# Attention output bias added by GpSimd to the source tile instead of the residual, and three smaller moves around it

## The chip, the cores and the metric

One NeuronCore of a Trainium2 chip runs the whole program. The metric is the device time of one execution in microseconds (us).

## The reference, cut to what matters

The input is src, 16 sequences of 512 tokens with 256 features, float32. An attention block with its own MLP comes first, then a second MLP with ternary weights:

```python
def attention(x):                       # x is the source, 16 heads of 16
    q, k, v = split(layer_norm(x, g1, be1) @ qkv_w + qkv_b)
    qf, kf = elu(q) + 1, elu(k) + 1
    kv, z = einsum('bhnd,bhne->bhde', kf, v), sum(kf)
    y = (qf @ kv) / max(qf . z, 1e-6)
    x1 = x + (y @ out_w + out_b)        # the residual and the bias of this change
    return x1 + gelu(layer_norm(x1, g2, be2) @ w1 + b1) @ w2 + b2
x = norm(src + attention(src))
x = norm(x + relu(x @ sign1(W1).T + b1) @ sign2(W2).T + b2)
```

## The kernel before, in words

The work goes in two stages over the same 16 sequences, which the kernel numbers 0 to 15. Each sequence lies as 128 partitions by 4 token tiles by 256 features. The first stage is the attention. Its output x goes to DRAM (`x_dram`). The second stage loads it again and does both MLPs, with a hardware loop over steps 1 to 13. This change touches that stage only at its edges.

The attention stage is written out: every engine has a function `attention_step(i)` (SP, GpSimd, ScalarE, VectorE, TensorE) that is called for i from 0 to 15, and each engine runs its own instructions in that order. The engines are tied together by counting semaphores. Products are float32 made of three passes over high and low parts: a tile T is kept as T_h, rounded by ScalarE, and T_l = T - T_h, made by VectorE.

In step i the following happens around the change.

- SP (line 328) stores x of sequence i-2 once `xb_done` says so, writes the block-transposed normalised source of i+1 to DRAM (`xhat_blocks`) and reads it back turned in four transfers, and then loads the source of i+3 into one of the 5 slots of `src_sb`. Then, behind the loop, x_in (sequence 0) is loaded for the second stage.
- GpSimd (line 471) computes the moments of source i+2 (`src_moments`), then in `scale` (line 301) the power -1/2 (rstd, line 306) and nmr (line 308). Then `add_bias(i-1)` (line 433) adds the bias row to the whole residual tile x_sb in place, once VectorE has finished it (`x_done`), and tells SP by `xb_done`. In steps 3 to 10 `low_piece` (its subtraction, line 452) follows, a low part of the MLP weights.
- ScalarE (line 618) normalises the source of i+1 (xhat), moves v, makes the exponentials, and at the end of a step makes the high part of the turned source (xT_h, line 578). In step 2 and 3 it first rounds a weight matrix (`high_w1`, `high_w2`), in steps 4 to 11 it sums absolute values of a weight.
- VectorE (line 873) does, in this order: key tile 0 (line 804), the second `divide` of step i-1 (line 853, y_sb), key tile 1, the two block transposes of the source i+1 (`blocks_of`, line 256), key tiles 2 and 3 with the key features (line 809), the low part of y (line 788), the statistics of source i+2 (line 774) with their first level (lines 283 and 284, pair and dif), query features 0 (line 816), the state scaling (`kv_state`: lines 824, 830 and 834), query features 1, the low part of the turned source (xT_l, line 870), the residual of i-1 (x_sb, line 798, in two halves), and the denominators and the first divide. Step 12 has the thresholds of the ternary weights (lines 993 to 998) ahead of xT_l.
- TensorE (line 1302) does the four key and value tiles, the transposes of y, the query product, the state product, the output projection of i-1 and the numerators. Key tile 1 waits for x_done of i-1 (it reuses the bank), tiles 2 and 3 for k0 and k1, the transposes of y for `y_done`.
- `shift_w1` (line 1389) multiplies the LayerNorm offset into w1, one column at a time, in two halves: 16 passes behind the state product of step 0, 16 ahead of that of step 1. `shift_b1` (line 978) on VectorE adds each half to b1.

The order on VectorE that the change works on is this:

```python
k_tile(i, 0)
divide(i - 1, 1)
k_tile(i, 1)
src_blocks_of(i + 1)
k_tile(i, 2)
```

Of the kernel before, what the change touches and what calls it, by code (L numbers as in the profile page):

```python
# [18 lines left out]
P = 128  # L19
# [39 lines left out]
def build(nc, src, qkv_w, out_w, w1, w2, fw1, fw2, cols_in, rows_in, const_in, out):  # L59
# [6 lines left out]
    with ExitStack() as whole:  # L66
# [185 lines left out]
        def blocks_of(source, result):  # L252


            for c in range(C):
                last = nc.vector.transpose(result.rearrange("p (j c t r) -> p c t j r", c=C, t=T, r=Q)[:, c],
                                           source[:, :, c * P:(c + 1) * P].rearrange("p t (j s) -> p t j s", s=Q))
            return last
# [58 lines left out]
        def _(sp):  # L317
# [10 lines left out]
            def attention_step(i):  # L328
# [5 lines left out]
                if i >= 2:  # L334
                    store_x(i - 2)
# [6 lines left out]
                if i < S - 3:  # L342
                    if i >= RING - 3:
                        sp.wait_ge(x_done, 2 * (i + 4 - RING))
                    load_src(i + 3)

# [4 lines left out]
            def store_x(i):  # L351

                sp.wait_ge(xb_done, i + 1)
# [54 lines left out]
            store_x(S - 2)  # L408
# [14 lines left out]
        def _(pool):  # L423
# [9 lines left out]
            def add_bias(i):  # L433


                pool.wait_ge(x_done, 2 * (i + 1))
                nc.gpsimd.tensor_tensor(x_sb[:], x_sb[:],
# [33 lines left out]
            def attention_step(i):  # L471
# [3 lines left out]
                if i >= 1:  # L475
                    if i == 1:
                        pool.wait_ge(s_rows_out, 16)
                    add_bias(i - 1)
# [8 lines left out]
            add_bias(S - 3)  # L487


            def mlp_step(i, back, front, ahead):  # L490
                if front:

                    if not back:
                        pool.wait_ge(kvz_done, 2 * C * S)
# [12 lines left out]
                if back and front:  # L507
                    add_ffn_bias(i)
                elif not back:
                    add_bias(S - 2)  # L510
                    add_bias(S - 1)
# [257 lines left out]
        def _(dve):  # L769
# [21 lines left out]
            def residual(i):  # L791

                for h in range(2):
                    dve.wait_ge(o_mm, 2 * i + h + 1)
                    if h == 0 and i >= 1:
                        dve.wait_ge(s_stored, 16 * i)
# [23 lines left out]
            def kv_state(i):  # L820
# [8 lines left out]
                for c in range(C):  # L829
                    nc.vector.tensor_scalar(kvz[:, c, P:KW], mask[:, P:KW], st[:, c, GB:GB + 1], None,  # L830
                                            ALU.mult).then_inc(kvz_done, 1)
# [27 lines left out]
            def src_blocks_of(j):  # L859

                dve.wait_ge(xhat_done, T * (j + 1))
                if exists(j, DIRECT + 1):
                    dve.wait_ge(s_blocks0, 16 * (j - DIRECT))
                blocks_of(xhat, src_blocks).then_inc(blocks0_done, 1)
# [8 lines left out]
            def attention_step(i, spare1=None, spare2=None, spare3=None, spare0=None):  # L873
# [12 lines left out]
                if exists(i, 1):  # L886
                    divide(i - 1, 1)
                k_tile(i, 1)
                if exists(i, DIRECT - 1) and ahead:
                    src_blocks_of(i + 1)  # L890
# [87 lines left out]
            def shift_b1(half):  # L978

                dve.wait_ge(b1_mm, half + 1)  # L980
                dve.wait_ge(s_mm, half + 1)
                part = slice(half * M // 2, (half + 1) * M // 2)
                nc.vector.tensor_tensor(b1c[:, part], (pS if half else pA)[:, SIDE:SIDE + M][:, part],
                                        cols[:, COL_B1:COL_B1 + M][:, part], ALU.add).then_inc(b1c_done, 1)
# [70 lines left out]
            shift_b1(0)  # L1055
            attention_step(1, lambda: scale_w1(0), lambda: scale_w1(1), lambda: shift_b1(1))
# [217 lines left out]
        def _(pe):  # L1274
# [27 lines left out]
            def attention_step(i, before_state=None, behind_state=None):  # L1302
# [45 lines left out]
                pe.wait_ge(kvz_done, 2 * C * (i + 1))  # L1348
# [40 lines left out]
            def shift_w1(half):  # L1389
# [3 lines left out]
                for m in range(half * M // 2, (half + 1) * M // 2):  # L1393
                    for c in range(C):
                        mm = nc.tensor.matmul((pS if half else pA)[:, SIDE + m:SIDE + m + 1], w1_raw[:, c, m * P:(m + 1) * P],
# [8 lines left out]
            attention_step(0, behind_state=lambda: shift_w1(0))  # L1404
            pe.wait_ge(wsplit, 2 * C + 2)
            attention_step(1, before_state=lambda: shift_w1(1), behind_state=lambda: pe.wait_ge(b1c_done, 1))
            attention_step(2, before_state=lambda: pe.wait_ge(b1c_done, 2))
            for i in range(3, LIMITS):
# [198 lines left out]
```

## Time and profile before

| | us |
|---|---|
| median of 3 runs (861.57 to 861.83) | 861.57 |
| the profiled execution | 861.18 |
| its span, first to last instruction | 859.4 |
| granted TensorE clock over the span, share of 2.4 GHz | 0.997 |

The span is what the profile shows. The attention stage takes the first 258 us of it, 14 to 17 us a step. Times in the rows below are microseconds from the start of the span. In a row of the order of time stand the start, the length, the engine, the line of the kernel, the operation, output and inputs, and xN for the number of instructions merged into the row; in brackets comes the idle time of the engine ahead of it and what ended it. PE is TensorE's matmul, PEld its weight load, DVE is VectorE, ACT ScalarE, POOL GpSimd, and SPq the DMA issues of SP. Buffer numbers are left out of names, so w_raw is also the space in which the source is turned.

### The profile page before, as it was taken

To read this page: it belongs to the slowest core of one execution; us is meant where nothing else is said; L and a number is where in the kernel's file an instruction comes from. 1 tells how busy PE (TensorE), PEld (TensorE's weight loads), DVE (VectorE), ACT (ScalarE), POOL (GpSimd) and SP (SyncE) were. 2 spreads that over 40 slices of the span, in tenths; PEclk is the share of its full clock that TensorE was granted. 3 is DMA by queue.
4 is the path that set the end of the run, shared out by engine and by line. 5 is a ranking of instruction groups with operands and counts; after the bars stand their busy time and mean duration, and the time that the engine had idled before them with its cause. 6 is when DMAs were issued, how large, how long until landed. Compare 5 with 4: busy or idle time off the path is not lost.

```text
span 859.4 us, 17035 instructions
## 1 busy us (share of the span) xinstructions
PE 849.3 (99%) x5853; PEld 736.3 (86%) x5853; DVE 725.4 (84%) x1762; ACT 526.2 (61%) x933; POOL 279.7 (33%) x286
## 2 busy tenths in 40 slices
PE   9999999999999999999999999999999999999997
PEld 7888888888888788988889888888988889888896
DVE  7889899999978798887878878788887878878776
ACT  4667667676665747475574846657475574845724
POOL 1032344533324414324053240424314152240421
PEclk9999999999999999999999999999999999999999
DMA  9224334343412122314222252322323223152201
GB/s 325 81 99 162 134 137 158 118 146 133 172 50 74 50 74 74 123 64 156 76 95 100 70 161 78 103 98 73 134 77 131 97 74 122 49 171 73 74 26 49
DMA packets 45690, 91.56 MB, mean 107 GB/s; under 512 B 4944, under 2 KB 29392, under 8 KB 45648
## 3 DMA queue, kind: packets, MB, share of 16 engines
q1 hardware_dynamic: 45232, 90.20, 30.7%
q10 hardware_dynamic: 416, 0.80, 0.3%
q8 instruction: 26, 0.43, 0.2%
q14 instruction: 16, 0.13, 0.0%
HBM read 52.71 MB, written 38.27 MB: 106 GB/s over the span
## 4 chain that ended last, share of the span: by engine, by line
PE 88%; DVE 5%; DMA 3%; ACT 2%; issue 1%; SPq 0%; POOL 0%; POOLq 0%; DVEq 0%; ACTq 0%
PE pH L1289 33%; PE pO L1440 14%; PE pO L1482 13%; PE pH L1462 13%; PE pO L1445 7%; PE pO L1289 2%; PE pT L1279 2%; PE pH L1357 2%; PE pT L1357 1%; DMA xhat_blocks<-w_raw 1%; DMA w_raw<-xhat_blocks 1%; PE pO L1329 1%; DVE xT_l L870 1%; DVE x_sb L798 1%; DVE uT_l L1192 0%
## 5 line engine op out<-in xcount | busy, mean ns | idle before, releaser
L306 POOL TENSOR_TENSOR rstd<-veps,half 128x4 f32<-128x4 f32 x62 | 74.7, 1204 | 396.0 <-DVE veps L299 394.3
L1440 PE MATMUL pO<-w_hl,hT_h 128*128 128x512 f32 x512 | 132.5, 395 | 0.0
L1066 DVE TENSOR_TENSOR hT_l<-pH,hT_h 128x512 fp32r<-128x512 f32 x128 | 87.0, 690 | 47.7 <-ACT hT_h L687 47.2
L682 ACT ACTIVATE pH<-pH,b1c 128x512 f32<-128x512 f32 x128 | 84.7, 662 | 51.4 <-PE pH L1289 44.1
L1440 PEld LDWEIGHTS pO<-w_hl,hT_h 128*128 128x128 f32 x512 | 91.5, 188 | 17.0
L732 ACT ACTIVATE u_sb<-pH,cols 128x512 f32<-128x512 f32 x128 | 86.9, 690 | 24.1 <-PE pH L1462 24.1
L1192 DVE TENSOR_TENSOR uT_l<-u_sb,uT_h 128x512 fp32r<-128x512 f32 x128 | 88.5, 693 | 6.0 <-ACT uT_h L736 1.8
L699 ACT ACTIVATE x1T_h<-x 128x512 fp32r<-128x512 f32 x28 | 16.2, 624 | 112.8 <-DMA x<-x_blocks 112.8
L1289 PE MATMUL pH<-x1T_h,w_h 128*128 128x512 f32 x256 | 79.3, 391 | 0.2 <-DVE x_sb L798 0.2
L687 ACT ACTIVATE hT_h<-pH 128x512 fp32r<-128x512 f32 x128 | 76.6, 599 | 4.0
L1289 PE MATMUL pH<-x1T_l,w_h 128*128 128x512 f32 x256 | 79.0, 390 | 0.0
L1462 PE MATMUL pH<-x2T_h,fq 128*128 128x512 f32 x256 | 78.7, 391 | 0.2 <-ACT x2T_h L556 0.2
L1289 PE MATMUL pH<-x1T_h,w_l 128*128 128x512 f32 x256 | 78.9, 389 | 0.0
L1462 PE MATMUL pH<-x2T_l,fq 128*128 128x512 f32 x256 | 78.5, 390 | 0.0
L1445 PEld LDWEIGHTS pO<-w_hl,hT_l 128*128 128x128 f32 x512 | 68.0, 188 | 5.6
L1482 PE MATMUL pO<-fq,uT_h 128*128 128x256 f32 (+1 forms) x511 | 69.8, 277 | 0.1
L1445 PE MATMUL pO<-w_hl,hT_l 128*128 128x256 f32 x512 | 68.8, 277 | 0.0
L1482 PE MATMUL pO<-fq,uT_l 128*128 128x256 f32 x496 | 66.3, 276 | 0.0
L1482 PEld LDWEIGHTS pO<-fq,uT_h 128*128 128x128 f32 x511 | 64.6, 188 | 1.7 <-DVE uT_h L1187 0.3
L1482 PEld LDWEIGHTS pO<-fq,uT_l 128*128 128x128 f32 x496 | 60.8, 188 | 0.0
L1462 PEld LDWEIGHTS pH<-x2T_h,fq 128*128 128x128 f32 x256 | 47.5, 188 | 11.3 <-DVE hT_l L1066 0.9
L1289 PEld LDWEIGHTS pH<-x1T_l,w_h 128*128 128x128 f32 x256 | 48.0, 188 | 10.4 <-DVE x1T_l L788 0.4
(171 smaller groups left out, 1834.3 us busy)
## 6 DMA issues: line engine op xcount, KB each, us to landing
x_blocks<-blocks SPq DMA_DIRECT2D x28, 512.0 KB, 2.6
src_sb<-src_dram SPq DMA_DIRECT2D x16, 512.0 KB, 4.3
x_dram<-x_sb SPq DMA_DIRECT2D x16, 512.0 KB, 2.7
x_in<-x_dram SPq DMA_DIRECT2D x16, 512.0 KB, 3.6
r_sb<-src_dram SPq DMA_DIRECT2D x16, 512.0 KB, 3.3
out_dram<-o_sb SPq DMA_DIRECT2D x15, 512.0 KB, 3.3
x<-x_blocks SPq DMA_DIRECT2D x56, 128.0 KB, 2.9
x_turned<-x_blocks SPq DMA_DIRECT2D x56, 128.0 KB, 3.0
```

The lines of the kernel that those rows point to most:

```text
L306: nc.gpsimd.tensor_tensor(rstd[n][:], veps[n][:], half4[:], ALU.pow).then_inc(scale_done[n], 1)
L682: nc.scalar.activation(pH[:, m % 4], pH[:, m % 4], ACT.Gelu, bias=b1c[:, m:m + 1]).then_inc(g_done, 1)
L687: nc.scalar.activation(hT[0][:, m], pH[:, m % 4], ACT.Copy).then_inc(hh_done, 1)
L732: nc.scalar.activation(u_sb[:, m], pH[:, m % 4], ACT.Relu, bias=cols[:, COL_FB1 + m:COL_FB1 + m + 1]).then_inc(u_done, 1)
L1066: nc.vector.tensor_tensor(hT[1][:, m], pH[:, m % 4], hT[0][:, m].bitcast(F32), ALU.subtract).then_inc(hl_done, 1)
L1192: nc.vector.tensor_tensor(uT[1][:, m], u_sb[:, m], uT[0][:, m].bitcast(F32), ALU.subtract).then_inc(ul_done, 1)
L1289: mm = nc.tensor.matmul(out_ap, lhs(a, w, c), rhs(a, w, c), start=n == 0 and c == 0, stop=n == 2 and c == chunks - 1)
L1357: mm = nc.tensor.matmul((pQ if t < 2 else pT)[:, t % 2, c * D:c * D + KW], qf[:, c, t * P:(t + 1) * P], kvz[:, c], start=True, stop=True)
L1440: return nc.tensor.matmul(pO[:, t % 2], hT[0][:, m, t * P:(t + 1) * P], w2_hl[:, m], start=m == 0, stop=m == M - 1)
L1445: nc.tensor.matmul(pO[:, t % 2, 0:D], hT[1][:, m, t * P:(t + 1) * P], w2_hl[:, m, 0:D], start=False, stop=False)
L1462: mm = nc.tensor.matmul(pH[:, m % 4], fq1[:, c, m * P:(m + 1) * P], x2T[a][:, c], start=a == 0 and c == 0, stop=a == 1 and c == C - 1)
L1482: return nc.tensor.matmul(bank[:, columns], uT[a][:, m, t * P:(t + 1) * P], fq2[:, m, columns], start=a == 0 and m == 0, stop=a == 1 and m ...
```

## The change

Five things are altered.

1. `add_bias(i)` of GpSimd now adds the bias row to the source of sequence i in its slot of `src_sb`, behind `scale` of step i (so after the statistics and the normalisation of that source are done), and no longer to x_sb. VectorE's residual waits for it (`xb_done`), TensorE and ScalarE do not. The last two adds stand behind the first scaling of the second stage.
2. The store of x waits for `x_done` alone. In a step of SP it stands last, as store_x(i-1), behind the turned reads and the load of a source.
3. VectorE's two block transposes are split: one behind key tile 0, one behind key tile 1, and the divide that stood between these tiles comes behind both.
4. `shift_w1` and `shift_b1` are no longer divided in halves: all 32 passes stand behind the state product of step 0, and one VectorE instruction adds the result.
5. The state scaling of the z columns is one instruction for both chunks instead of two.

```diff
         def blocks_of(source, result, chunks=range(C)):
-            for c in range(C):
+            for c in chunks:
@@ SP
                     load_src(2)
-                if i >= 2:
-                    store_x(i - 2)
                 if turns:
...
                     load_src(i + 3)
+                if i >= 1:
+                    store_x(i - 1)
...
             def store_x(i):
-                sp.wait_ge(xb_done, i + 1)
+                sp.wait_ge(x_done, 2 * (i + 1))
                 sp.dma_start(rows_of(x_dram, i), x_sb[:]).then_inc(s_stored, 16)
...
             load_x(1)
-            store_x(S - 2)
             store_x(S - 1)
@@ GpSimd
             def add_bias(i):
-                pool.wait_ge(x_done, 2 * (i + 1))
-                nc.gpsimd.tensor_tensor(x_sb[:], x_sb[:],
+                slot = src_sb[:, i % RING]
+                pool.wait_ge(stats_done[LN_SRC], T * (i + 1))
+                pool.wait_ge(xhat_done, T * (i + 1))
+                nc.gpsimd.tensor_tensor(slot, slot,
                                         row_out[:].rearrange("p (o d) -> p o d", o=1).broadcast_to([P, T, D]),
                                         ALU.add).then_inc(xb_done, 1)
...
                 scale(pool, LN_SRC, i + 2)
-                if i >= 1:
-                    if i == 1:
-                        pool.wait_ge(s_rows_out, 16)
-                    add_bias(i - 1)
+                if i == 0:
+                    pool.wait_ge(s_rows_out, 16)
+                add_bias(i)
...
             scale(pool, LN_X, 0)
-            add_bias(S - 3)
+            add_bias(S - 2)
+            add_bias(S - 1)
...
-                        pool.wait_ge(kvz_done, 2 * C * S)
+                        pool.wait_ge(kvz_done, (C + 1) * S)
...
-                elif not back:
-                    add_bias(S - 2)
-                    add_bias(S - 1)
@@ VectorE
                     dve.wait_ge(o_mm, 2 * i + h + 1)
-                    if h == 0 and i >= 1:
-                        dve.wait_ge(s_stored, 16 * i)
+                    if h == 0:
+                        dve.wait_ge(xb_done, i + 1)
+                        if i >= 1:
+                            dve.wait_ge(s_stored, 16 * i)
...
-                for c in range(C):
-                    nc.vector.tensor_scalar(kvz[:, c, P:KW], mask[:, P:KW], st[:, c, GB:GB + 1], None,
-                                            ALU.mult).then_inc(kvz_done, 1)
+                nc.vector.tensor_tensor(kvz[:, :, P:KW], mask[:, P:KW].rearrange("p (o n) -> p o n", o=1)
+                                        .broadcast_to([P, C, HC]), st[:, :, GB:GB + 1].broadcast_to([P, C, HC]),
+                                        ALU.mult).then_inc(kvz_done, 1)
...
-            def src_blocks_of(j):
-                dve.wait_ge(xhat_done, T * (j + 1))
-                if exists(j, DIRECT + 1):
-                    dve.wait_ge(s_blocks0, 16 * (j - DIRECT))
-                blocks_of(xhat, src_blocks).then_inc(blocks0_done, 1)
+            def src_blocks_of(j, c):
+                if c == 0:
+                    dve.wait_ge(xhat_done, T * (j + 1))
+                    if exists(j, DIRECT + 1):
+                        dve.wait_ge(s_blocks0, 16 * (j - DIRECT))
+                last = blocks_of(xhat, src_blocks, (c,))
+                if c == C - 1:
+                    last.then_inc(blocks0_done, 1)
...
-                if exists(i, 1):
+                if late:
+                    src_blocks_of(i + 1, 0)
+                elif exists(i, 1):
                     divide(i - 1, 1)
                 k_tile(i, 1)
-                if exists(i, DIRECT - 1) and ahead:
-                    src_blocks_of(i + 1)
+                if late:
+                    src_blocks_of(i + 1, 1)
+                    divide(i - 1, 1)
...
-            def shift_b1(half):
-                dve.wait_ge(b1_mm, half + 1)
-                dve.wait_ge(s_mm, half + 1)
-                part = slice(half * M // 2, (half + 1) * M // 2)
-                nc.vector.tensor_tensor(b1c[:, part], (pS if half else pA)[:, SIDE:SIDE + M][:, part],
-                                        cols[:, COL_B1:COL_B1 + M][:, part], ALU.add).then_inc(b1c_done, 1)
+            def shift_b1():
+                dve.wait_ge(b1_mm, 1)
+                nc.vector.tensor_tensor(b1c[:], pA[:, SIDE:SIDE + M], cols[:, COL_B1:COL_B1 + M],
+                                        ALU.add).then_inc(b1c_done, 1)
...
-            shift_b1(0)
-            attention_step(1, lambda: scale_w1(0), lambda: scale_w1(1), lambda: shift_b1(1))
+            shift_b1()
+            attention_step(1, lambda: scale_w1(0), lambda: scale_w1(1))
@@ TensorE
-                pe.wait_ge(kvz_done, 2 * C * (i + 1))
+                pe.wait_ge(kvz_done, (C + 1) * (i + 1))
...
-            attention_step(0, behind_state=lambda: shift_w1(0))
+            attention_step(0, behind_state=shift_w1)
             pe.wait_ge(wsplit, 2 * C + 2)
-            attention_step(1, before_state=lambda: shift_w1(1), behind_state=lambda: pe.wait_ge(b1c_done, 1))
-            attention_step(2, before_state=lambda: pe.wait_ge(b1c_done, 2))
-            for i in range(3, LIMITS):
+            attention_step(1, behind_state=lambda: pe.wait_ge(b1c_done, 1))
+            for i in range(2, LIMITS):
                 attention_step(i)
```

## Rows read from the trace of the kernel before

**Rows 1.** The page's busy time of each engine

```profile
PE 849.3 (99%) x5853; PEld 736.3 (86%) x5853; DVE 725.4 (84%) x1762; ACT 526.2 (61%) x933; POOL 279.7 (33%) x286
```

**Rows 2.** TensorE in order of time: first key matmuls of steps 2, 9, 10, 15

```profile
46.14 0.70 PE L1289 MATMUL pH<-wqkv_h,xT_h 128*128 128x512 f32 x2
...
152.36 0.71 PE L1289 MATMUL pH<-wqkv_h,xT_h 128*128 128x512 f32 x2
...
167.13 0.71 PE L1289 MATMUL pH<-wqkv_h,xT_h 128*128 128x512 f32 x2
...
242.10 0.70 PE L1289 MATMUL pH<-wqkv_h,xT_h 128*128 128x512 f32 x2
```

**Rows 3.** VectorE and SP in order of time, step 5

```profile
94.42 0.68 DVE L853 TENSOR_TENSOR y_sb<-pT,rden 128x512 f32<-128x512 f32 x1
...
95.03 0.36 SPq L354 DMA_DIRECT2D x_dram<-x_sb  x1
...
95.35 1.30 DVE L256 STREAM_TRANSPOSE w_raw<-xhat 128x512 f32<-128x512 f32 x2
...
96.67 0.32 SPq L338 DMA_DIRECT2D xhat_blocks<-w_raw  x1
...
100.91 1.75 SPq L341 DMA_DIRECT2D w_raw<-xhat_blocks  x4
...
103.06 0.37 DVE L830 TENSOR_SCALAR kvz<-mask,pO 128x8 f32<-128x8 f32 x2
```

**Rows 4.** DMA by queue, 97 to 98 us: packets, MB, share of 16 engines

```profile
q8 instruction: 1, 0.02, 5.8%
```

**Rows 5.** VectorE in order of time, steps 4 and 9

```profile
86.27 0.16 DVE L284 TENSOR_TENSOR dif<-bn 128x4 f32<-128x4 f32 x1
...
90.04 1.29 DVE L870 TENSOR_TENSOR xT_l<-w_raw,xT_h 128x512 fp32r<-128x512 f32 x2 [1.14 <-ACT xT_h L578]
...
162.52 0.16 DVE L284 TENSOR_TENSOR dif<-bn 128x4 f32<-128x4 f32 x1
...
165.06 1.28 DVE L870 TENSOR_TENSOR xT_l<-w_raw,xT_h 128x512 fp32r<-128x512 f32 x2
```

**Rows 6.** SP and VectorE in order of time, steps 13 and 14

```profile
222.02 0.35 SPq L367 DMA_DIRECT2D x_in<-x_dram  x1
...
234.04 0.74 DVE L774 BATCH_NORM_STATS2 bn<-x_in 128x6 f32<-128x256 f32 x2
```

**Rows 7.** TensorE in order of time, steps 0 and 1

```profile
24.66 1.58 PE L1279 MATMUL pT<-ident,xhat 128*128 128x128 f32 x8 [1.07 <-ACT xhat L562]
...
38.22 1.84 PE L1395 MATMUL pO<-cols,w_raw 128*128 128x1 f32 x16
```

**Rows 8.** Windows of TensorE: stretch, its length, PE busy, granted clock, DMA, GB/s

```profile
25.00:29.00 4.00, 4.00 (x23) 0.57 0.21 84
```

**Rows 9.** Lines L283 and L437, all instructions: ns min/median/max

```profile
L283 DVE TENSOR_TENSOR pair<-bn x62: 156/168/1149, 5.7 to 840.3; 128x8 f32<-128x8 f32 x62
...
L437 POOL TENSOR_TENSOR x_sb<-x_sb,row_out x16: 2382/2398/2409, 45.5 to 274.4; 128x1024 f32<-128x1024 f32 x16
```

**Rows 10.** GpSimd and VectorE in order of time, steps 9 and an MLP step

```profile
165.17 1.23 POOL L308 TENSOR_TENSOR nmr<-nmean,rstd 128x4 f32<-128x4 f32 x1
...
324.41 2.40 POOL L502 TENSOR_TENSOR r_sb<-r_sb,row_b 128x1024 f32<-128x1024 f32 x1 [0.16 <-POOL r_sb L499]
...
326.41 0.43 DVE L283 TENSOR_TENSOR pair<-bn 128x8 f32<-128x8 f32 x1
```

**Rows 11.** GpSimd's nmr and VectorE's xT_l in order of time, steps 2 and 12

```profile
58.94 0.20 POOL L308 TENSOR_TENSOR nmr<-nmean,rstd 128x4 f32<-128x4 f32 x1
...
59.33 1.29 DVE L870 TENSOR_TENSOR xT_l<-w_raw,xT_h 128x512 fp32r<-128x512 f32 x2 [0.42 <-ACT xT_h L578]
...
210.44 0.20 POOL L308 TENSOR_TENSOR nmr<-nmean,rstd 128x4 f32<-128x4 f32 x1
...
210.92 1.29 DVE L870 TENSOR_TENSOR xT_l<-w_raw,xT_h 128x512 fp32r<-128x512 f32 x2
```

More of the change, by code:

```diff
@@ L250, in last_high, with blocks_of @@
             return (uh_act, m // 2 + 1) if m % 2 == 0 else (uh_done, M * (S - 1) + m // 2 + 1)
-        def blocks_of(source, result):
-            for c in range(C):
+        def blocks_of(source, result, chunks=range(C)):
+            for c in chunks:
                 last = nc.vector.transpose(result.rearrange("p (j c t r) -> p c t j r", c=C, t=T, r=Q)[:, c],
@@ L1387, in _, with shift_w1 @@
             pe.wait_ge(wsplit, 2 * C)
-            def shift_w1(half):
+            def shift_w1():
                 pe.wait_ge(bq_done, 2 * C)
                 pe.wait_ge(s_w1, 16)
-                for m in range(half * M // 2, (half + 1) * M // 2):
+                for m in range(M):
                     for c in range(C):
-                        mm = nc.tensor.matmul((pS if half else pA)[:, SIDE + m:SIDE + m + 1], w1_raw[:, c, m * P:(m + 1) * P],
+                        mm = nc.tensor.matmul(pA[:, SIDE + m:SIDE + m + 1], w1_raw[:, c, m * P:(m + 1) * P],
                                               cols[:, COL_BE2 + c:COL_BE2 + c + 1], start=c == 0, stop=c == C - 1)
```

## The prediction, on record before the changed kernel was run

> **What bounds the kernel now.** I read the engine shares first: TensorE is busy for 99% of the span, VectorE for 84%, GpSimd for 33% [rows 1]. A share over two stages says little, so the second view is the order of time. The MLP stage behind about 258 us is one unbroken run of matmuls in the chain that ended last, and the change leaves its inner loop alone. What can move lies in the 16 attention steps.
>
> There I take as a step's start the first key matmul. An undisturbed step lasts 167.13 - 152.36 = 14.77 us, and in it the chain names TensorE alone. From step 2 (46.14) to step 15 (242.10) are 13 steps, 195.96 us, against 13 x 14.77 = 192.01. So TensorE loses **3.95 us** to waits in this stretch [rows 2]. The starts between, of the kind shown, put it in steps 3 and 4 (0.22 each), 5, 6 and 7 (0.95, 0.94, 0.50), 12 (0.98) and 13 (0.31); step 14 gives 0.15 back. Each pays for what came late in the step before it.
>
> What these waits are is to be read from step 5. The turned source goes from VectorE's block transposes (95.35, for 1.30) out to DRAM (96.67) and back (100.91), through ScalarE's high part to VectorE's low part xT_l (L870), then through the residual to the key tile that frees TensorE, and round to the next transposes. That write landed after 4.24 us; its usual time is 2.6. The x store was issued 1.64 us ahead of it, and a packet of instruction queue 8 ran in 97 to 98, busy for 5.8% of 16 engines for 1 us, 0.93 us of one DMA engine [rows 3, 4]. In step 4 the read back was late instead, and xT_l began 90.04 - 86.27 = 3.77 us behind the last level-0 moment (call that moment T). In an undisturbed step it begins at 165.06 - 162.52, T + 2.5. The loss of the following step is about the delay beyond T + 2.8: TensorE has 0.3 us of slack and no more [rows 5].
>
> **The change part by part.**
>
> Source turned in halves. The divide that stood ahead of key tile 1 (0.68, in order behind it 0.65) moves behind the second transposes, so the write is issued **0.65 us earlier** against the key tiles [rows 3]. The divide itself ends some 1.3 us later. Who waits for it is TensorE's transposes of y, 2.75 us of matmuls behind the tile that k0 frees; the divide then ends 0.65 + 0.42 + 0.65 + 0.65 = 2.4 behind k0. It stays covered by 0.35 us. If that cover went, TensorE would lose at most 1.0 a step.
>
> Stores. Each store leaves behind the turned reads and the next source load, at x_done, so it is issued 1.64 + 2.40 (the add it no longer waits for) - 0.65 = 3.4 us ahead of the next step's write instead of 1.64, and lands in 2.7, before it. On the SP queue nothing urgent stands behind its wait, with one exception. The load of x_in (222.02) now stands behind the store that waits for residual 11 or 12, and moves to between 214 and 228.3; with some 4 us to land it is there by 232.5. Its first reader is at 234.0 [rows 6]. Zero, with up to 1.0 if the transfers pile up before the last turned write.
>
> With 0.65 us of lead and the store out of the way the four long chains of steps 4, 5, 6 and 11 come back to T + 3.1, 3.1, 2.3 and 3.1 if the delay by the instruction packet stays whole, and to about T + 2.4 if only the packet's own 0.93 is left of it. Without any new wait this removes 3.2 of the 3.95 us; the other 0.75 comes from steps 2, 3 and 12, which are late by ScalarE's weight pass and by the thresholds and not by the transfer.
>
> State scaling. Two instructions of 0.23 (0.37 together) become one of some 0.2 over 16 columns [rows 3]. It lies ahead of the last query features, in VectorE's order; TensorE is paced elsewhere. I count it once, at the last attention step, where x_sb ends the wait: **-0.15**.
>
> Bias shift undivided. Step 1 loses 16 passes of one column, from 38.22 for 1.84 us, 0.16 of it beside the next product: 1.68 on TensorE's path, or 0.105 a pass. Step 0 gains them behind its own 16. There TensorE sat idle for 1.07 us before 24.66, waiting for xhat, so from 23.59. The 16 more passes end at 23.59 + 1.68 - 0.16 = 25.1, 0.4 late. Net **-1.3 us** [rows 7, 8]. Right behind this stretch the granted clock averaged 0.57 from 25 to 29 us, so it stood for most of it at the 1.2 GHz level, 4 x 0.43 = 1.7 us of full rate lost. With the idle gap filled by thin passes it may stay at the upper level (-1.7) or fall for somewhat longer (+1.0). The nearest row is this one, with thin passes ahead of the drop, so I take no difference and keep both ends.
>
> Bias by GpSimd. VectorE's new wait in the residual is for an add made a whole step before; the last two adds move from the MLP's head to the idle time ahead of it, off any path (the one pair of 1.15 us goes there, covered by TensorE's products). The place of the others decides. The add of 2.40 us leaves its old place, where VectorE was reading PSUM, and goes **right behind nmr** (the second of the two scaling operations of LayerNorm). What VectorE does there is xT_l, two inputs in SBUF. The rows show such a pair in collision. VectorE's pair, 0.17 us by its median, takes 0.43 from 326.41 and ends at 326.84; GpSimd's add of our size (ours takes 2.40 by its median) ends at 326.81. That comes back in each MLP step, and once in full: its maximum is 1.15. The other way round, nmr takes 1.23 instead of 0.20 when xT_l has begun 0.11 ahead of it, and ends with it [rows 5, 9, 10]. So whoever begins first keeps the other out to its end.
>
> By the Trainium skill (SBUF — State Buffer, Who interferes with whom) a VectorE instruction with two SBUF inputs contends with a GpSimd instruction that reads SBUF, and the later one waits until the first is done. The rows agree for pair and for nmr; no row shows an add against xT_l itself, and by the rule it would come out as in the sum below, without it as in the first rival.
>
> Where is xT_l late enough? The add can start at nmr's end, T + 2.85. In undisturbed steps xT_l goes first, nmr waits as it does now, and the add then runs beside instructions that read PSUM: free. In step 2 nmr ends at 59.14 and xT_l starts at 59.33, held by ScalarE, which passes over a weight first; step 3 is alike, 0.20 apart. In step 12 it is 210.64 and 210.92, less 0.15 from the state scaling, held by three thresholds [rows 11]. None of this moves with the transfer. There the add wins by 0.1 to 0.2 us, and xT_l starts when it ends: 59.14 + 2.40 = 61.54 instead of 59.33, **+2.2**; again +2.2; and +2.1: together **+6.5**, with no slack to take it up. Ends: 0, and 2.4 each.
>
> Step 4 is the open one: T + 3.12 if the read stays as late as it was, above 2.85. Its source load and instruction packet stay beside it; steps 5 and 11 lose a store. I take step 4 as blocked, **+2.4** (T + 5.25 less 2.8), 5 and 11 as free; the ends are none and all three.
>
> Sum: -3.2 - 1.3 - 0.15 + 6.5 + 2.4 = **+4.25**. The profiled execution took 861.18 us (859.4 of span), 0.39 below the median of 861.57. 861.18 + 4.25 = 865.4.
>
> **The rivals.** (A) **No collision**, faster: the add slips behind xT_l, or yields. For it: two of the three margins are 0.2 us, and 13 steps of 16 are harmless. Against: the rows of pair. The 3.2 go and nothing comes: 861.18 - 3.2 - 1.3 - 0.15 = 856.5. It decides if xT_l begins before the add in steps 2, 3 and 12. Chance 0.28. (B) **Three collisions and no more**, the packets' delays shrinking to their own 0.93: 865.4 - 2.4 = 863.0, no measurable change. Chance 0.20. (C) **More of them**: steps 5 and 11 too (+2.4 each), or GpSimd's weight piece of 1.3 us, queued right behind the add in steps 3 to 10, keeps VectorE out as well: 866.7 to 871. For it: VectorE's two xT_l kept nmr out back to back. Chance 0.20.
>
> **How the numbers follow.** Forecast 865.4 with chance 0.32; A 0.28, B 0.20, C 0.20. A measurement of this kernel can tell about 0.2%, 1.7 us, from no change, so faster is A, 0.28; same is B, 0.20; slower is the forecast and C, 0.52. Both signs hold much. The range goes from 855.5 (A) to 869.0, leaving out A with the clock kept and the far end of C. The forecast's own range, by the clock and the stall sizes, is 863.3 to 867.
>
> **What would show it.** xT_l beginning or ending right behind the end of a 2.4 us add in steps 2, 3 and 12, and the next step 2.4 us over 14.77; nowhere else, or in step 4 besides, confirms the forecast. All steps at 14.8 means A. The 16 passes gone from step 1, with step 2's start 1.3 us earlier, confirms the shift. Write times of 2.6 in all steps would say that the store made the delays. Wrong would be a TensorE wait on y, a late x_in, or a low clock that lasts past 30 us.

## The result, and the profile after

The change makes the kernel slower. Four runs of it took 870.83, 871.80, 871.84 and 879.03 us (median 871.82); four of the kernel before on the same chip took 861.57 to 863.09 (median 861.70). The ratio is 1.0129 [1.0084, 1.0174]. The prediction said 865.4 and slower, with a range up to 869.0: the sign came out, the size did not. The profiled execution took 871.80 us, with a span of 870.0, against 859.4: **+10.6 us** to be explained.

The first two rows of the page of after answer to [rows 1]. TensorE has 4.1 us more of busy time, VectorE 7.2, and the span has grown by more than either.

```profile
span 870.0 us, 17031 instructions
...
PE 853.4 (98%) x5853; PEld 739.2 (85%) x5853; DVE 732.6 (84%) x1745; ACT 525.5 (60%) x933; POOL 282.6 (32%) x286
```

TensorE in order of time, kernel after, answers to [rows 2]: the first key matmuls of steps 1 to 5, 10 and 11.

```profile
30.82 1.04 PE L1293 MATMUL pH<-wqkv_h,xT_h 128*128 128x512 f32 x2
46.84 0.70 PE L1293 MATMUL pH<-wqkv_h,xT_h 128*128 128x512 f32 x2
61.46 0.72 PE L1293 MATMUL pH<-wqkv_h,xT_h 128*128 128x512 f32 x2
78.37 0.71 PE L1293 MATMUL pH<-wqkv_h,xT_h 128*128 128x512 f32 x2
97.33 0.71 PE L1293 MATMUL pH<-wqkv_h,xT_h 128*128 128x512 f32 x2
...
174.84 0.71 PE L1293 MATMUL pH<-wqkv_h,xT_h 128*128 128x512 f32 x2
189.46 0.72 PE L1293 MATMUL pH<-wqkv_h,xT_h 128*128 128x512 f32 x2
```

A difference of two such starts is the length of a step. All of them, worked out in this way for five kernels (the others are described below; 13 undisturbed steps are 190.06 us at 14.62 and 192.01 at 14.77):

| step | before | after | low_apart | gated_again | kvz_only |
|---|---|---|---|---|---|
| 1 | 17.11 | 16.02 | 15.68 | 15.66 | 17.16 |
| 2 | 14.76 | 14.62 | 14.62 | 14.73 | 14.63 |
| 3 | 14.99 | **16.91** | **16.88** | 14.92 | 15.03 |
| 4 | 14.99 | **18.96** | **16.89** | 14.99 | 15.00 |
| 5 | 15.72 | 14.61 | **16.88** | 14.97 | 15.71 |
| 6 | 15.71 | **19.01** | **16.90** | 14.88 | 15.70 |
| 7 | 15.27 | 14.62 | 14.69 | 14.61 | 15.37 |
| 8 to 10 | 14.78, 14.77, 14.77 | 14.62, 14.65, 14.62 | 14.72, 14.69, 14.69 | 14.69, 14.60, 14.64 | 14.64, 14.62, 14.64 |
| 11 | 14.75 | **16.82** | **16.68** | 14.63 | 15.48 |
| 12 | 15.75 | 14.73 | 14.83 | 14.75 | 15.40 |
| 13 | 15.08 | **17.00** | **16.89** | 14.88 | 14.97 |
| 14 | 14.62 | 14.63 | 14.60 | 14.60 | 14.59 |
| start of step 2 | 46.14 | 46.84 | 44.86 | 44.49 | 46.30 |

In after eight of the 13 steps from 2 on are within 0.11 us of 14.62, and five are far over it: by 2.29, 4.34, 4.39, 2.20 and 2.38, together 15.60. Each of the five pays for a VectorE xT_l (now L873) that ended late because the moved add (L438) kept VectorE out in the step before. GpSimd and VectorE in order of time, kernel after, steps 2, 3, 5, 6, 10 and 12, answer to [rows 5, 11]:

```profile
59.56 0.20 POOL L308 TENSOR_TENSOR nmr<-nmean,rstd 128x4 f32<-128x4 f32 x1
59.71 2.39 POOL L438 TENSOR_TENSOR src_sb<-src_sb,row_out 128x1024 f32<-128x1024 f32 x1
60.04 3.21 DVE L873 TENSOR_TENSOR xT_l<-w_raw,xT_h 128x512 fp32r<-128x512 f32 x2 [0.57 <-ACT xT_h L576]
...
76.63 2.36 POOL L438 TENSOR_TENSOR src_sb<-src_sb,row_out 128x1024 f32<-128x1024 f32 x1
76.95 4.26 DVE L873 TENSOR_TENSOR xT_l<-w_raw,xT_h 128x512 fp32r<-128x512 f32 x2 [0.57 <-ACT xT_h L576]
78.95 1.71 POOL L453 TENSOR_TENSOR w_l<-w_scaled,w_h 128x512 fp32r<-128x512 f32 x1
...
107.48 0.16 DVE L284 TENSOR_TENSOR dif<-bn 128x4 f32<-128x4 f32 x1
110.20 2.38 POOL L438 TENSOR_TENSOR src_sb<-src_sb,row_out 128x1024 f32<-128x1024 f32 x1
112.52 1.72 POOL L453 TENSOR_TENSOR w_l<-w_scaled,w_h 128x512 fp32r<-128x512 f32 x1
113.04 1.75 DVE L873 TENSOR_TENSOR xT_l<-w_raw,xT_h 128x512 fp32r<-128x512 f32 x1
...
128.88 1.28 DVE L873 TENSOR_TENSOR xT_l<-w_raw,xT_h 128x512 fp32r<-128x512 f32 x2
129.57 2.85 POOL L438 TENSOR_TENSOR src_sb<-src_sb,row_out 128x1024 f32<-128x1024 f32 x1
...
187.71 2.91 POOL L438 TENSOR_TENSOR src_sb<-src_sb,row_out 128x1024 f32<-128x1024 f32 x1
188.29 2.87 DVE L873 TENSOR_TENSOR xT_l<-w_raw,xT_h 128x512 fp32r<-128x512 f32 x1
190.56 1.74 POOL L453 TENSOR_TENSOR w_hl<-w_raw,w_hl 128x512 fp32r<-128x512 f32 x1
...
219.16 2.37 POOL L438 TENSOR_TENSOR src_sb<-src_sb,row_out 128x1024 f32<-128x1024 f32 x1
219.27 2.29 DVE L1002 TENSOR_SCALAR thr<-thr 128x2 f32<-128x2 f32 x1
```

What to look for is who waits. In step 2 the add is under way when xT_l comes 0.33 us behind it; the two xT_l instructions last 3.21 instead of 1.29 and end at 63.25, 1.15 behind the add. In step 3 the low weight piece (L453) is queued right behind the add: it takes 1.71 instead of 1.30, and the pair of xT_l 4.26. Step 5 shows the turns: the add ends at 112.58, the first xT_l goes, the piece takes its turn at about 112.9 (it ends at 114.24 and needs 1.30), and the second xT_l, at 113.04, ends at 114.79, 0.55 behind the piece. In step 10 the add slips in between the two xT_l. In step 6 xT_l came first, and the add is the one that waits (2.85). In step 12 it is not xT_l that the add keeps out but the last of the three thresholds ahead of it, an operation on two columns with one input: 2.29 instead of 0.17. It ends with the add, and xT_l starts behind it, at 221.59.

A second row explains why two of the five cost over 4 us. TensorE by windows, kernel after (stretch, length, PE busy, granted clock, DMA, GB/s), around the start and in step 4:

```profile
24.00:25.00 1.00, 1.00 (x10) 0.85 1.07 418
25.00:28.00 3.00, 3.00 (x15) 0.50 0.20 80
28.00:31.00 3.00, 3.00 (x16) 0.50 0.00 0
31.00:32.00 1.00, 1.00 (x5) 0.74 0.00 0
...
79.00:80.00 1.00, 0.54 (x3) 1.00 0.00 0
80.00:81.00 1.00, 0.00 (x0) 1.00 0.00 0
...
82.00:83.00 1.00, 0.54 (x2) 0.86 0.00 0
83.00:84.00 1.00, 1.00 (x4) 0.50 0.72 295
84.00:85.00 1.00, 1.00 (x4) 0.50 0.59 238
85.00:86.00 1.00, 1.00 (x4) 0.50 0.00 0
86.00:87.00 1.00, 1.00 (x6) 0.93 0.00 0
```

TensorE stood idle for 1.72 us and, after a few matmuls, for another 0.47, and then ran at the 1.2 GHz level from 82.7 to 86.1: 0.14 + 3 x 0.5 + 0.07 = 1.71 us of full rate. The same happens in step 6, from 116.9 to 120.3. So the 4.3 us come in three pieces: 2.3 for the add, 1.05 because xT_l ends that much later behind a doubled block (T + 7.30 in step 3 and T + 7.31 in step 5, against T + 6.25 in step 2, T being VectorE's dif), and 1.0 that is left for the clock. That this last piece is the clock's, two kernels below show: their doubled steps are 3.3 us over where it stays up and 4.3 where it falls.

The start answers to [rows 7, 8]. The 32 thin passes run from 21.57 to 25.7, and the clock is at its lower level from 24.7 to 31.5 (0.3 + 6 + 0.5 = 6.8 us), where before it was so for 3.5 us of the stretch from 24 to 35. Step 2 starts at 46.84, **0.70 later** than before instead of 1.3 earlier.

The account of the span: collisions +15.60, other excess +0.14 against 3.95 before, the undisturbed step 13 x (14.62 - 14.77) = -1.95, the start +0.70, and the last steps and the second stage +0.06 (270.14 - 252.64 = 17.50 against 16.65, and 599.86 behind it against 600.65). 15.60 + 0.14 - 3.95 - 1.95 + 0.70 + 0.06 = 10.6.

The 0.06 hides two larger terms. The last step is 0.85 longer, because the turned read of step 14 landed late (ScalarE's xT_h begins 5.6 us behind the read's issue instead of 4.4); in six of the 14 profiled executions the last step is 17.3 to 17.6 us and in the others 16.2 to 16.7, kvz_only among the long ones, so it need not come from the change. The second stage is 0.8 shorter, and that does come with the change: 599.8 to 600.1 us in all twelve kernels without an add at the head of that stage, 600.6 and 600.7 in the two that have one, before and kvz_only. There the add (274.42 to 276.81) held VectorE's first pair; no pair of after is longer than 0.37. VectorE in order of time, kernel before:

```profile
275.69 1.15 DVE L283 TENSOR_TENSOR pair<-bn 128x8 f32<-128x8 f32 x1
```

### The profile page after: what moved, and what is told of

Its sections match the earlier page's. It is cut to its first block, busy times and chain, and to the rows that moved or that the text cites. A ratio compares the mean times of both kernels' runs of the same rounds, so it can differ in the third digit from the quotient of the medians.

```text
span 870.0 us, 17031 instructions
## 1 busy us (share of the span) xinstructions
PE 853.4 (98%) x5853; PEld 739.2 (85%) x5853; DVE 732.6 (84%) x1745; ACT 525.5 (60%) x933; POOL 282.6 (32%) x286
## 4 chain that ended last, share of the span: by engine, by line
PE 86%; DVE 6%; DMA 3%; ACT 2%; issue 1%; SPq 0%; POOL 0%; POOLq 0%; DVEq 0%; ACTq 0%
PE pH L1293 33%; PE pO L1443 14%; PE pO L1485 13%; PE pH L1465 13%; PE pO L1448 7%; PE pO L1293 2%; PE pT L1283 2%; DVE xT_l L873 1%; PE pT L1361 1%; PE pH L1361 1%; DMA xhat_blocks<-w_raw 1%; DMA w_raw<-xhat_blocks 1%; DVE x_sb L798 1%; PE pO L1333 1%; DVE uT_l L1196 1%
## 5 line engine op out<-in xcount | busy, mean ns | idle before, releaser
L697 ACT ACTIVATE x1T_h<-x 128x512 fp32r<-128x512 f32 x28 | 16.2, 625 | 113.5 <-DMA x<-x_blocks 113.5
L581 ACT ACTIVATE v_sb<-pH 128x256 f32<-128x256 f32 x64 | 24.6, 384 | 59.0 <-PE pH L1293 58.8
```

Source lines behind the costliest of these rows:

```text
L581: nc.scalar.activation(v_sb[:, t].rearrange("p c g n -> p (c g) n")[:, :, 0:GB], pKV[:, 1 - t % 2, D:2 * D].rearrange("p (c n) -> p c n", ...
```

## The experiments

Kernels of one group ran on one chip beside runs of the kernel before, whose median is given with the group.

**Group 1, beside the kernel before at 863.90 us (13 runs): is it the add, and what doubles it?**

*gated* is the changed kernel with one wait more: the add waits until xT_l of the same step is through.

```diff
                 pool.wait_ge(xhat_done, T * (i + 1))
+                pool.wait_ge(xl_done, 2 * min(i + 2, S))
                 nc.gpsimd.tensor_tensor(slot, slot,
```

> The changed kernel, with one more wait ahead of GpSimd's add: it starts only when VectorE has finished the low part of the turned source (xT_l) of the same step. Theory (the add and xT_l keep each other out): no xT_l lasts over 1.3 us, the five late steps of the changed kernel (3, 4, 6, 11 and 13, together 15.6 us over 14.62) fall back to 14.6 to 15.0, and the time comes to 855.5 to 858. Rival (the loss is from the divide put behind the second transposes, or from the stores): the late steps stay late and the time stays above 868.

Measured: 857.52 us (855.38 to 858.88), 0.9907 [0.987, 0.9944] of before, 14 us under the changed kernel's 871.82. VectorE and GpSimd in order of time, kernel gated, step 3: the add waits for 1.75 us (the profile names ScalarE's xhat as its releaser; xT_l had ended at 76.85), and nobody pays.

```profile
75.56 1.29 DVE L874 TENSOR_TENSOR xT_l<-w_raw,xT_h 128x512 fp32r<-128x512 f32 x2 [0.56 <-ACT xT_h L577]
...
77.03 2.41 POOL L439 TENSOR_TENSOR src_sb<-src_sb,row_out 128x1024 f32<-128x1024 f32 x1 [1.75 <-ACT xhat L561]
79.40 1.28 POOL L454 TENSOR_TENSOR w_l<-w_scaled,w_h 128x512 fp32r<-128x512 f32 x1
```

No step from 2 on is over 15.92 us now, and the 15.6 us of collisions are gone. The place of the add, not the add, was the cost.

*low_apart* leaves the add where the change put it and holds back the low weight piece alone.

```diff
                 pool.wait_ge(w_hi, k // 4 + 1)
+                pool.wait_ge(xl_done, 2 * (k + 3 + 2))
```

> The changed kernel, with GpSimd's low pieces of the weights (steps 3 to 10) waiting for xT_l of their step; the add stays where it is. Theory (a low piece queued right behind the add keeps VectorE out a second time, the second half of the loss in steps 4 and 6): these two steps come down from 19.0 to about 17.0 us, steps 3, 11 and 13 stay at 16.8 to 17.0, and the time is 867.5 to 868.5. Rival (the double loss in steps 4 and 6 comes from a late transfer): they stay at 19 and the time at 871 to 872.

Measured: 869.60 us (866.30 to 874.79, 10 runs), 1.0068 [1.0042, 1.0093]. Every collision costs 2.1 to 2.3 now (the table, six of them), xT_l takes 3.19 in step 3 instead of 4.26, no step is at 19.0, and the clock stays at its upper level behind each. So the queued piece made the two 4.3 us steps: through its own turn, and the low clock came only with the longer idle stretch that it makes. The total falls by less than the single steps, since step 4 collided here too.

*shift_halves* is the changed kernel with `shift_w1` and `shift_b1` in halves again, as before; the diff is the reverse of that part.

> The changed kernel with the bias shift divided in halves again, 16 thin passes in step 0 and 16 in step 1. Theory (32 thin passes in a row are followed by twice as long a stretch at the 1.2 GHz level, which costs 1.8 us in step 0 against 1.1 saved in step 1): the granted clock is low for some 3 us and not for 7, step 1 starts at 29.0 instead of 30.8 and step 2 at 46.1 instead of 46.8; the time falls by 0.7 us, to about 871. Rival (the low stretch belongs to the place in the program and not to the passes): clock low for 7 us as in the changed kernel, and no gain or a loss of 1.

Measured: 875.09 us (872.76 to 875.65), 1.0111 [1.0074, 1.0147]: no faster than the changed kernel (1.0129). The clock stood at 1.00 from 24 to 35 us in its profiled execution. The next group shows why that is no proof.

*add_moved* is the kernel before with the add alone moved (its waits and the store's with it).

> The kernel before with the add alone moved: on the source slot right behind the scaling, the residual waiting for it, the store waiting for x_done in its old place on SP. Transposes, divide, state scaling and bias shift stay as before. Theory (the place of the add costs, and the earlier transfer of the halves only shields from it): collisions in steps 2, 3 and 12 as in the changed kernel and in more of the steps with a late transfer (4, 5, 11), so the time is 870 to 880. Rival (the loss comes from the halves and the late divide): 860 to 863.

Measured: 877.38 us (873.86 to 882.01), 1.0132 [1.0090, 1.0174]. The add by itself makes the whole loss, and more. Its steps give the three sizes a second time, over 14.76: 2.2 to 2.5 (steps 3, 10 and 13, single), 3.3 (steps 4 and 5, doubled, clock at 1.00 throughout), 4.3 (steps 6 and 11, doubled, with the clock at 0.58 from 119 to 123 us in step 6). shift_halves has the same pair within one execution: steps 5 and 11 are 3.3 and 3.4 over 14.62 with the clock up, steps 4 and 6 are 4.3 over with 3.5 us of low clock each. The fall comes in some of the doubled steps and not in others with as long a wait. TensorE by windows, kernel add_moved, one of either:

```profile
80.00:85.00 5.00, 2.88 (x11) 1.00 0.16 65
...
115.00:119.00 4.00, 2.33 (x12) 1.00 0.00 0
119.00:123.00 4.00, 3.54 (x10) 0.58 0.32 131
```

**Group 2, beside the kernel before at 862.92 us (11 runs): by what does the add block, and what are the other parts worth?**

*write_only* is low_apart with six memsets in the add's place, behind nmr, that only write SBUF. The bias is left out of the computation.

```diff
+                for n in range(5):
...
+                    nc.gpsimd.memset(idle_sb[:], 0.5).then_inc(idle_done, 1)
+                pool.wait_ge(idle_done, 5 * i + 5)
+                nc.gpsimd.memset(idle_sb[:], 0.25).then_inc(xb_done, 1)
-                nc.gpsimd.tensor_tensor(slot, slot,
...
```

> The changed kernel with GpSimd's low pieces behind xT_l (as in low_apart) and, in the add's place, six memsets of 512 columns of an unused tile: about as long on GpSimd, but they read nothing from SBUF. The bias of the output projection is left out of the result. Theory (VectorE's second SBUF input meets GpSimd's reads): no xT_l over 1.3 us although memsets run beside it, steps 14.6 to 15.0, time 855 to 860. Rival (any long GpSimd instruction there holds VectorE up): xT_l waits for the running memset to end, up to 0.5 us each, or for all of them, 2.2 us, and the time is 862 to 870.

Measured: 857.45 us (855.93 to 858.76), 0.9943 [0.9923, 0.9962]. GpSimd and VectorE in order of time, kernel write_only, step 2:

```profile
57.89 2.86 POOL L443 MEMSET idle_sb<- 128x512 f32 x5
60.81 0.53 POOL L445 MEMSET idle_sb<- 128x512 f32 x1
...
58.24 1.29 DVE L879 TENSOR_TENSOR xT_l<-w_raw,xT_h 128x512 fp32r<-128x512 f32 x2 [0.56 <-ACT xT_h L582]
```

and step 12:

```profile
205.48 2.86 POOL L443 MEMSET idle_sb<- 128x512 f32 x5
...
205.37 0.66 DVE L1006 TENSOR_SCALAR thr_neg<-thr 128x2 f32<-128x2 f32 x1
206.06 0.55 DVE L1008 TENSOR_SCALAR thr<-thr 128x2 f32<-128x2 f32 x1
```

xT_l starts and ends inside 3.4 us of GpSimd writes and takes its usual 1.29. For xT_l it is not a busy GpSimd that holds VectorE out, but one that reads. The Trainium skill (SBUF — State Buffer, Who interferes with whom) says that a VectorE instruction with two SBUF inputs contends with a GpSimd instruction that reads SBUF and not with one that only writes it; these rows and those of step 2 above agree with both halves. It also says (SBUF — State Buffer, SBUF: two separate sides) that whoever starts first gets the shared pair of ports "for the whole instruction": the rows agree, and show besides that a whole instruction is one of the pair of xT_l, so that GpSimd can come in between.

In step 12 a write is enough. Two thresholds, from SBUF to SBUF, take 0.66 and 0.55 beside the memsets instead of 0.2 and 0.17, and end within 0.03 us of the ends of the first and the second memset (206.01 and 206.59). xT_l comes at T + 3.85, and step 13 is 15.73 us, the one step of this kernel from 2 on over 15.0. So the freedom of xT_l beside writes does not hold for every VectorE instruction.

*gated_again* (the same code as gated), *gated_halves* (gated with the shift in halves) and *gated_whole* (gated with both block transposes behind key tile 1 and the divide ahead of it, as before).

> The same kernel as gated, for the comparison within one call with the three that follow: 856 to 858.5, ratio 0.991 to 0.995 to the kernel before.

> gated with the bias shift divided in halves again. Theory now (the granted clock behind the thin passes differs from run to run; what the undivided shift saves is the 1.3 us of thin passes that fill an idle gap): 1.3 us slower than gated_again, in all profiles step 1 starts some 0.4 earlier and step 2 some 0.9 to 1.3 later at the same clock. Rival (more thin passes bring a longer low clock, as the first profile of the changed kernel has it): 0.7 us faster than gated_again.

> gated with the transposes whole again and the divide ahead of key tile 1, as before. Theory (the halves give the transfer 0.65 us of lead, worth something only where it is late): in steps with an instruction packet on the way (4, 5, 10 or 11) xT_l starts 0.65 us later, each of the following steps is 0.3 to 0.7 us longer, and the time is 1 to 3 us over gated_again. Rival (removing the store from ahead of the write already mends the late transfers): no difference, within 0.5 us.

Measured: 857.24 (855.28 to 858.41), 857.34 (856.45 to 858.19) and 856.62 us (855.73 to 857.86); ratios 0.9938 [0.9921, 0.9954], 0.9939 [0.9924, 0.9953] and 0.9927 [0.9912, 0.9942]. Neither the undivided shift nor the halves of the turned source can be told from nothing, and the 1 to 3 us that I had expected of undoing the halves did not come. Two executions of the same code settle the clock. TensorE by windows, first kernel gated, then gated_again:

```profile
24.00:35.00 11.00, 11.00 (x56) 0.69 0.20 75
```

```profile
24.00:35.00 11.00, 10.36 (x67) 1.00 0.20 74
```

The same 32 passes are followed by 6.8 us of low clock in one execution (11 x 0.31 = 3.4 us of rate lost) and by none in the other; the kernel before and kvz_only have 0.84, add_moved with 16 passes 0.69. Dividing the shift does not decide it, and the theory behind shift_halves falls. At equal clock the undivided shift is worth less than the 1.3 us predicted. From the start of step 0 to that of step 2 it takes 32.1 to 32.2 us undivided against 33.0 divided at a clock of 1.00, 33.0 against 33.8 to 33.9 at 0.84, and 34.5 to 34.6 against 34.9 at 0.69. The kernels with 32 passes (eight of them) show 1.00 three times, 0.84 twice and 0.69 three times; the six with 16 passes show 1.00 once, 0.84 four times and 0.69 once.

**Group 3, beside the kernel before at 862.21 us (19 runs): single parts.**

*kvz_only* is the kernel before with the state scaling in one instruction; *moved_gated* is add_moved with the wait of gated; *gated_store_old* is gated with the store of x back in its old place in SP's order; *gated_aside* is gated with ScalarE's weight work behind the high part of the turned source instead of ahead of it.

```diff
                 q_part(i)
-                if aside:
-                    aside()
                 if exists(i, DIRECT - 1):
                     split_src(i + 1)
...
+                if aside:
+                    aside()
```

> The kernel before with the state scaling as one instruction, nothing else. Theory (the last query features stand behind the scaling on VectorE and end the wait of the numerators, so each attention step is 0.15 us shorter): undisturbed steps 14.62 instead of 14.77 us, the time 1.5 to 2 us lower, ratio about 0.998. Rival (TensorE's products alone set 14.77): undisturbed steps stay at 14.77 and the time within 0.3 us.

> add_moved with GpSimd's add waiting for xT_l: the kernel before with the add alone moved, and free of the collision. Theory (only the collision made the move dear): back from 877 to the kernel before or slightly under it, 860 to 863, undisturbed steps 14.75, late steps where a transfer is late. Rival (the add on the source costs something by itself, in the residual's new wait): over 865.

> gated with the store of x in its old place on SP, at the head of a step (its wait is x_done). Theory (an instruction packet on one DMA engine makes a transfer late, with or without a store beside it): write and read times as in gated, 2.6 us but for one or two of 3.3 to 4.5, time within 1 us of gated, 856 to 858.5. Rival (the store ahead of the write makes it late): three or four writes over 3.3 us and a time 2 to 3 us over gated.

> gated with ScalarE's weight work of steps 2 to 11 (rounding a matrix, sums of absolute values) behind the high part of the turned source and not ahead of it. Theory (in steps 2 and 3 the rounding holds xT_l up to T + 3.0, beyond the 2.8 that TensorE can bear): steps 3 and 4 fall from 14.95 to 14.62, the time to 0.7 us under gated, about 856.3. Rival (the normalisation behind it is late then, and with it the transposes of the next step): steps 3 and 4 over 15.5, the time 1 to 2 us over gated.

| | median (lowest to highest) | ratio to before |
|---|---|---|
| kvz_only | 860.46 (858.68 to 862.78), 11 runs | 0.9976 [0.9964, 0.9988] |
| moved_gated | 859.72 (859.08 to 861.21), 9 runs | 0.9968 [0.9955, 0.9981] |
| gated_store_old | 855.87 (854.76 to 857.17), 6 runs | 0.9923 [0.9906, 0.9940] |
| gated_aside | 856.36 (855.01 to 858.37), 6 runs | 0.9928 [0.9911, 0.9944] |

kvz_only: the undisturbed step is 14.62 to 14.64 instead of 14.77. VectorE and TensorE in order of time, kernel kvz_only, step 9:

```profile
163.61 0.16 DVE L829 TENSOR_TENSOR kvz<-mask,pO 128x16 f32<-128x16 f32 x1
...
165.22 1.10 PE L1357 MATMUL pH<-kvz,qf 128*128 128x136 f32 x8
```

In the kernel before the scaling took 0.37 and that group of numerators began at 165.29 and took 1.17. The state scaling stands ahead of the query features for which TensorE's numerators wait, so it is on TensorE's path in every step: 13 x 0.14 is 1.8 us, and the medians differ by 1.75.

moved_gated: the add in its new place costs nothing once it stands behind xT_l, on the old kernel as well (877.38 in one group, 859.72 in the other, 1.0132 against 0.9968). Of the 2.5 us by which it comes out under the kernel before, 0.6 lie in the second stage (600.04 us against 600.63, see above). The rest I can't explain: from step 2 to step 15 it takes 195.81 us in the profiled execution, before 195.96.

gated_store_old: the store's place in SP's order makes no difference, because what it waits for sets its time. SP in order of time, kernel gated_store_old, step 5: the store leaves 3.5 us ahead of the write from its old place too, and the write still takes 4.06 from issue to the read's.

```profile
91.06 0.36 SPq L354 DMA_DIRECT2D x_dram<-x_sb  x1
94.57 0.32 SPq L338 DMA_DIRECT2D xhat_blocks<-w_raw  x1
98.63 1.75 SPq L341 DMA_DIRECT2D w_raw<-xhat_blocks  x4
```

DMA by queue, same kernel, 94 to 99 us (packets, MB, share of 16 engines): beside the write runs no store, but one packet of the instruction queue, as in [rows 4].

```profile
q8 instruction: 1, 0.02, 1.8%
...
xhat_blocks<-w_raw SPq DMA_DIRECT2D x1, 512.0 KB, 4.0
```

In after the write of step 5 is late in the same way (101.87 to 106.31, 4.4 us, its store 4.1 us ahead). That I took the store for half of the delay was wrong. That the instruction packet makes it stays an inference, for no run is without these packets. In the 14 traces each of the 38 writes of steps 2 to 13 that took over 2.7 us has one in its stretch, and no write without one took longer; some that one touches took 2.6 all the same. The write of step 14 takes 3.1 to 3.3 in eight kernels without such a packet, but there x_in is loaded beside it, and 0.84 to 0.96 MB move in its stretch instead of 0.52; it costs nothing that shows (the last step is 16.4 in gated with the late write and 16.4 in gated_store_old without).

gated_aside: steps 3 and 4 go to 14.61 and 14.62 from 14.92 and 14.99 in gated_again. xT_l starts at T + 2.39 in steps 2 and 3 instead of T + 3.03. So ScalarE's pass over a weight held them, as [rows 11] suggested, by 0.7 us in all; between medians it does not show.

## Why the prediction was wrong in size and right in sign

- **The mechanism** was right: an add begun ahead of xT_l holds it out to its own end. Steps 2, 3 and 12 collided as said, steps 2 and 12 at 2.29 and 2.38 where I had 2.2 and 2.1. In step 12 the time was right and the place was not: the add won against the last threshold, not against xT_l. Gated, write_only and low_apart show the mechanism three ways.
- **The step that failed: the sum of the collisions**, 6.5 + 2.4 = 8.9 in the prediction and 15.60 in the profile. Three things are in the missing 6.7. First, the weight piece queued behind the add, which I had as part of rival C (866.7 to 871, chance 0.20): 2 x 1.05. Second, the low clock behind the longer idle stretch, which I did not have at all: 2 x 1.0. Third, the number. Step 4 was free (xT_l at T + 2.40), but steps 5 and 10 were blocked, one by a late write and one by an xT_l at T + 2.69 instead of T + 2.39, a delay that cost nothing in the kernel before: 2.3 + 2.2, less the 2.4 that I had for step 4. The last 0.5 is the size of the three collisions that were foreseen, 2.29, 2.29 and 2.38 where I had 6.5 in all. What came is nearest to rival C, and the range, up to 869.0, had left out its far end.
- **The margins.** I treated each step as blocked or free by a time read from one execution. Where the time of xT_l hangs on a transfer, one execution doesn't say: in step 4 it is ready at T + 2.40 in after, and free, and at T + 2.97 to T + 3.63 in low_apart, shift_halves and add_moved, and blocked.
- **Waits removed, -3.2.** Step 5's write came late again, so the store was not what delayed it. The sum also took the best end: at its own T + 3.1, with T + 2.8 borne, 0.3 us would have stayed in each of three steps. Of 3.95 us, 1.83 are left in gated_again (191.89 - 190.06) and 3.43 in gated (193.49 - 190.06). In after they vanish from the sum only because the late write of step 5 is counted under its collision.
- **State scaling, -0.15 once.** Wrong: it is -0.15 in each step. "TensorE is paced elsewhere" failed, and TensorE's rows had it: in step 9 of the kernel before the numerators follow 0.32 behind the last pair of the projection (164.97 to 165.29), where those pairs follow each other every 0.23, as the numerators do in kvz_only.
- **Bias shift, -1.3.** At equal clock -0.9, -0.8 and -0.4. Step 1 gave back 1.45 (17.13 in shift_halves, 15.68 in low_apart) where I had 1.68, and step 0 took 0.6 where I had 0.4. The end that I kept for a longer low clock, +1.0, was too small: 3.3 us more of the low level came, 1.65 us of rate, and it lasted past 30 us, which I had named as a sign of being wrong. By the counts above it goes with the execution; that the change has no part in it is not shown.
- **Source in halves, stores.** As part of the sum they were to bring most of the 3.2; gated_whole and gated_store_old show no gain from either between medians. Of the costs put at nothing, the later divide and x_in were nothing; the last adds were not a cost but a gain of 0.6 to 0.8 us, so the pair of 1.15 us does not seem to have been covered by TensorE's products.
- **Rival A**, 856.5, is what the kernel does once the collision is taken out: 857.52, 857.24, 855.87 in three groups. That the number fits so well is partly luck: the waits and the shift gave less than its sum has, the state scaling 1.8 more and the last adds 0.7 more.

The version to keep is the change with one wait more, in any of these forms: 0.9907 to 0.9939 of the kernel before, 5.6 to 6.4 us under it. Some 2 of them are the state scaling.

## What to carry to other kernels

Before a GpSimd instruction that reads SBUF is moved, list what VectorE reads from SBUF in that stretch, the instructions with two SBUF inputs first and the small ones behind them too, and order the two by a semaphore rather than by a margin of 0.2 us: one wait on the idle engine was worth 14 us here. Price a collision with what is queued behind the blocker and with what an idle TensorE does to its clock, 2.3, 3.3 or 4.3 us for the same add. An instruction that TensorE waits for through another one counts in every step, however small it is: two instructions made one saved 1.8 us.

## What the runs showed of the hardware that was not expected

- VectorE and GpSimd take turns over the reads of SBUF instruction by instruction. Two xT_l of 0.68 us queued back to back let in an add (step 10) or a low piece (steps 3 and 5) between them; but in step 9 of before nmr was kept out by both (1.23, [rows 10]), so it doesn't come each time.
- TensorE went to 1.2 GHz for 3.4 us behind 2.2 us of idle time within one step, in 2 of 2 doubled steps of after, in 2 of 4 of shift_halves and in 2 of 4 of add_moved; behind the 14 single collisions of these kernels and low_apart (1.2 to 1.6 us of idle time, 2.2 in step 10 of add_moved) never.
- A VectorE operation on two columns, from SBUF to SBUF, was held by a GpSimd add (2.29 us instead of 0.17) and by GpSimd memsets as well (0.55 and 0.66), where the long xT_l ran beside memsets freely.
- The low clock behind the thin passes of step 0 is 0, 3.5 or 6.8 us long in executions of the same kernel or of kernels alike there, 0 to 3.4 us of rate.
